# Two chunks' transposes move from DMA to TensorE, and VectorE's order of evictions, masks and statistics changes

### What is the reference?

```python
x = x + 0.5 * ffn(layernorm(x))       # ffn: blocks of 32 on an FP6 grid, times quantized weight, + bias
x = x + attn(layernorm(x))
x = x + 0.5 * ffn(layernorm(x))

def attn(X):                          # 8 heads of 128, S = 2048, D = 1024
    q, k, v = heads(X @ Wq), heads(X @ Wk), heads(X @ Wv)
    scores = einsum('bhnd,bhmd->bhnm', q, k) / sqrt(128)
    ret = einsum('bhnm,bhmd->bhnd', scores * decay, v)   # decay: gamma_h ** (n - m), causal
    ret = (ret - ret.mean(-1)) * rsqrt(ret.var(-1) + 1e-6)
    return silu(X @ W_G) * flat(ret) @ W_O
```

### Which lines change?

Chunk 5's quantized rows and chunk 2's normalized rows are turned by TensorE and copied by ScalarE, and their two DMA transposes go. From chunk 2 on VectorE masks chunk i-1's scores before it evicts f1 of chunk i+3. From chunk 4 to 11 it evicts wo and takes its statistics before the first statistics of chunk i+5. In the written-out part `q2(1)` comes ahead of `st2(4)` and `st1(8)`, `evQ(3)` ahead of `norm(2)`, and GpSimd and SyncE follow the new order.

```diff
-X1_DMA = 5
-T_DMA = 2
+X1_DMA = 6
+T_DMA = 3
-         + ["x0", "w6", "w7", "x1", "x2", "t0", "t1", "k0", "x3", "q0", "x4"]
+         + ["x0", "w6", "w7", "x1", "x2", "t0", "t1", "k0", "x3", "q0", "x4",
+            "x5", "t2"]
...  # prog_sync
-        xdt1(5)
-
-        tt(2)
...
+        xdt2(1)
         tt(4)
-        xdt2(1)
...  # prog_vector
+        mask(2)
         ev1(6)
-        mask(2)
...
         zmul(2)
+        q2(1)
         st2(4)
         st1(8)
-        q2(1)
...
         for i in range(STEADY, NC):
+            mask(i - 1)
             if i + 3 < NC:
                 ev1(i + 3)
-            mask(i - 1)
...
-            if i + 5 < NC:
-                st1(i + 5)
             if i < LATE - 1:
                 evO(i - 2)
                 st3(i - 2)
+            if i + 5 < NC:
+                st1(i + 5)
...  # prog_scalar
         evG(1)
+        xcp(5)
+
+        e.wait_ge(sem["t_v"], 1)
+        turned("t2", tt_sb[0])
...
+        evQ(3)
         norm(2)
-        evQ(3)
...  # prog_tensor, ret(0)
-                e.wait_ge(sem["s_tb"], TURN_NO["x4"] + 1)
+                e.wait_ge(sem["s_tb"], TURN_NO["t2"] + 1)
...
         proj(1, "g")
+        xtr(5)
+        e.wait_ge(sem["s_t"], 3)
+        turn("t2", t_sb)
         proj(0, "v")
...  # prog_gpsimd
+        xd2(1)
         sm2(4)
         sm1(8)
-        xd2(1)
...
+            if i < LATE - 1:
+                sm3(i - 2)
             if i + 5 < NC:
                 sm1(i + 5)
-            if i < LATE - 1:
-                sm3(i - 2)
```

### What does the profiler show before the change?

One profiled execution on the slowest core, in us unless ns is written; L12 is line 12 of the kernel. 1 busy time (PEld: TensorE's weight loads), 2 busy tenths in 40 slices (PEclk: granted clock), 3 DMA queues, 4 the chain that ended last, 5 costly groups with the idle time before them and its releaser, 6 DMA issues.

```text
span 498.2 us, 8192 instructions; the slowest of 8 cores (495.0 to 498.2 us)
## 1 busy us (share of the span) xinstructions
PE 437.1 (88%) x2440; PEld 213.2 (43%) x2440; DVE 346.8 (70%) x656; ACT 189.1 (38%) x268; POOL 256.3 (51%) x328
## 2 busy tenths in 40 slices
PE   0226799869998899999999999999999999999995
PEld 0113354425444445454444444454545454554442
DVE  3887876346888958777776859585865575755772
ACT  1556373134343160605243251616060625524310
POOL 0888774142567455464645464535542625336243
PEclk9999999979999899999999999999999999999999
DMA  7999999985354374466373443434342533435143
GB/s 202 313 180 182 177 158 186 150 116 86 82 90 96 91 181 69 116 85 128 63 139 74 128 86 87 84 76 44 83 91 49 74 77 63 55 73 64 43 149 126
DMA packets 101563, 54.99 MB, mean 110 GB/s; under 512 B 90896, under 2 KB 91152, under 8 KB 101520
## 3 DMA queue, kind: packets, MB, share of 16 engines
q1 hardware_dynamic: 96096, 43.96, 42.5%
q0 software_dynamic: 5280, 10.49, 14.2%
q10 hardware_dynamic: 144, 0.03, 0.0%
HBM read 34.28 MB, written 8.39 MB: 86 GB/s over the span
## 4 chain that ended last, share of the span: by engine, by line
PE 48%; DVE 27%; issue 11%; DMA 6%; POOL 4%; ACT 2%; DVEq 1%; POOLq 0%; ACTq 0%; SPq 0%
PE p L812 44%; DVE arena L435 5%; DMA arena<-arena 5%; DVE arena L445 3%; DVE arena L523 3%; DVE p L420 2%; DVE arena L475 2%; DVE arena L485 2%; DVE arena L504 2%; DVE arena L448 1%; DMA arena<-wf 1%; POOL arena L1096 1%; DVE arena L526 1%; DVE arena L449 1%; PE pstate L902 1%
## 5 line engine op out<-in xcount | busy, mean ns | idle before, releaser
L812 PE MATMUL p<-arena 128*128 128x512 bf16 x1760 | 391.4, 381 | 13.4 <-DMA arena<-arena 8.7
L812 PEld LDWEIGHTS p<-arena 128*128 128x128 bf16 x1760 | 170.5, 98 | 217.7 <-issue 23.9
L435 DVE BATCH_NORM_STATS2 arena<-arena 128x6 f32<-128x512 f32 x96 | 66.4, 692 | 8.7 <-DVE arena L485 2.1
L667 ACT ACTIVATE arena<-arena 128x1024 bf16<-128x1024 f32 x16 | 19.9, 1241 | 127.8 <-POOL arena L1063 127.8
L1103 POOL TENSOR_TENSOR arena<-arena 128x1024 bf16<-128x1024 fp8e4 x16 | 34.3, 2145 | 54.3 <-DVE arena L450 54.3
L679 ACT ACTIVATE arena<-p,arena 128x128 bf16<-128x128 f32 x128 | 46.3, 468 | 26.1 <-POOL arena L1076 26.1
L445 DVE TENSOR_REDUCE arena<-arena 128x32 f32<-128x1024 f32 x29 | 35.3, 1216 | 25.0 <-ACT arena L658 19.0
L514 DVE TENSOR_TENSOR arena<-p,arena 128x1024 bf16<-128x1024 f32 x16 | 19.6, 1222 | 37.9 <-PE p L812 37.6
L1096 POOL TENSOR_TENSOR arena<-arena 128x1024 bf16<-128x1024 fp8e4 x16 | 30.5, 1908 | 29.7 <-DVE arena L450 29.7
L902 PE MATMUL pstate<-arena 128*128 128x128 bf16 x152 | 14.2, 251 | 35.1 <-POOL arena L1039 27.9
L450 DVE SCALAR_TENSOR_TENSOR arena<-arena 128x1024 fp8e4<-128x1024 f32 x29 | 38.7, 1336 | 3.4 <-DVE arena L449 0.5
(11 more groups left out here) (52 smaller groups left out, 397.8 us busy)
## 6 DMA issues: line engine op xcount, KB each, us to landing
arena<-x SPq DMA_DIRECT2D x16, 512.0 KB, 4.4
out<-arena SPq DMA_DIRECT2D x16, 512.0 KB, 2.9
arena<-wf SPq DMA_DIRECT2D x8, 512.0 KB, 11.4
arena<-wk POOLq DMA_DIRECT2D x2, 1024.0 KB, 21.1
arena<-wq POOLq DMA_DIRECT2D x2, 1024.0 KB, 32.2
arena<-wg POOLq DMA_DIRECT2D x2, 1024.0 KB, 40.6
arena<-wv POOLq DMA_DIRECT2D x2, 1024.0 KB, 40.9
arena<-wo POOLq DMA_DIRECT2D x2, 1024.0 KB, 35.6
```

Source lines behind the costliest of these rows:

```text
L435: step(e.bn_stats(bn_ln[:, n, 6 * half:6 * half + 6], x[:, 512 * half:512 * half + 512]))
L812: last = e.matmul(pair[:, half * 512:half * 512 + 512], lhs[:, kc, :], w[:, kc, half * 512:half * 512 + 512], start=(kc == 0), stop=(kc == ...
```

### How fast was the old version?

| what | value |
|---|---|
| time, median of 3 | 500.14 us |
| time of the profiled execution | 500.05 us |
| span of its slowest core | 498.2 us (all cores 495.0 to 498.2) |
| mean granted TensorE clock, by core | 0.984 to 0.990 |
| TensorE busy | 437.1 us (88%) |
| VectorE busy | 346.8 us (70%) |
| GpSimd busy | 256.3 us (51%) |
| ScalarE busy | 189.1 us (38%) |
| TensorE waits for ends of DMA transposes | 8.7 us in 2 waits, the longest 6.1 |
| VectorE masks that TensorE's ret waits for | 3.6 us in 8 waits, the longest 0.8 |
| VectorE evictions of wo that TensorE waits for | 1.5 us in 6 waits, the longest 0.6 |

### What was predicted before the run?

TensorE was taken to bound the loop, and a relay between TensorE and VectorE the start. The terms summed as 500.1 - 7 - 1 - 6.5 = 485.6 us; predicted 486 us, range 482 to 492.

### What happened to the run time?

Change in run time: -2.7%.

The changed kernel takes 487.47 us at the median, against 500.55 us of the kernel before: a ratio of 0.9731 (95% interval 0.9706 to 0.9757), 13.1 us less. The profiled execution took 486.20 us, with core spans of 481.7 to 484.4.

The account below looks back on a forecast made before the run.

Parts of the forecast that it names:

- The start: f1 of chunk 5: its 6.11 us DMA-transpose wait and 2.0 us of clock go, two turns cost about 0.9; minus 7 us.
- The loop: In seven chunks, TensorE's 0.9 us idle behind the mask and evO vanishes, VectorE keeping slack; minus 6.5 us.
- the second term: f2 of chunk 1: earlier `q2(1)` removes its 2.54 us transpose wait and low-clock start, then chunk 3's mask is last; minus 1 us.
- The way named for a slower end: Chunk 1's k and q transposes hold up scores, later first statistics delay VectorE: about 500 us; within 0.5% 0.04, slower 0.02.

### Why was the prediction right, and where it was not?

Forecast were 486 us (482 to 492), measured 487.47. The cause of the gain is waits on TensorE's path that are gone: one in front of f1 of chunk 5 (6.11 us and the low clock behind it; the stretch is 7.65 us shorter) and two in every chunk of the loop (without them a chunk is 0.97 us shorter, seven times). Each was measured alone: with the two turns and all orders old the kernel took 493.63 us against 497.93 of the kernel before on that chip, with the loop's order alone 494.26 against 500.43.

**The start.** Forecast were 7 us from f1 of chunk 5: 6.11 us of waiting for its DMA transpose and 2.0 us of low clock, less 0.9 for two turns. The stretch from chunk 0's scores to chunk 1's fell from 22.85 to 15.20 us (median of eight cores), 7.65 less, and the turns take 0.9 of TensorE ahead of it, 91.52 to 92.41 us on one core: an estimate of 6.75 net. The clock is in it: over 104.49 to 108.50 us the kernel before had a granted clock of 0.50, that is 1.2 GHz, after TensorE had stood still from 98.4 us; over 98.7 to 110.1 us the changed kernel has 1.00, that is 2.4 GHz. With the turns alone the same 15.20 us were measured and no later stage gave any of it back, as forecast. Leaving chunk 2's turn to DMA in the changed kernel made this stretch half a microsecond longer at the median; the turn of chunk 5's rows is the one that counts.

The transpose was slow: issued at 88.77 us, it landed 15.5 us later, and f1 began at 104.49; the median of the eleven transposes of such rows in that trace is 3.1 us. That the traffic of the moment made it slow is likely and not shown. The DMA view of the kernel before, 80 to 106 us, has for each queue the packets, the MB and the share of sixteen engines' time:

```profile
q0 software_dynamic: 1444, 2.85, 69.7%
q1 hardware_dynamic: 3190, 0.86, 46.3%
```

The first carries the weight loads, the second transposes and row loads; their shares sum to 116%, against 56.7% over the whole run. The Trainium skill, DMA: Bandwidth & Descriptors, section Queues, rings and completion order, says that each DMA engine takes turns between the queues it has work for, a packet at a time; both queues had packets under way here, which fits, and no run separates this from other causes. In a run with only the loop's order changed, the eight cores waited 2.8 to 5.8 us and spread from 17.86 to 23.09 us over this stretch. So the 7.65 us is a median and no constant: timed alone, beside a kernel before of 497.9 us, the turns brought 4.3 us (2.9 to 5.7) in the slowest core's time. Why it was less there stays open.

**The loop.** Forecast were 6.5 us: seven chunks at 0.9 us of TensorE idle (which make 6.3). Measured were 6.80, from 188.52 to 181.72 us, a chunk of 25.96 in place of 26.93. The trace has no wait of TensorE over 0.15 us left there. The cause was right, and the size within half a microsecond. What the forecast left out is that the two waits do not add. In the old order, VectorE's evictions and statistics from evV to evO, followed by q, g and v on TensorE, close a round of 26.9 us: in the kernel before, evV begins at 241.32 us, VectorE pauses no longer than 0.24 us until evO ends at 257.36, q, g and v follow from 257.50, and the next evV begins one period later. The exchange of mask and ev1 does not shorten this round; evO ahead of the statistic does. With the mask early and evO put back behind the statistic, the wait for the mask vanished, the wait for evO grew from 0.19 to 0.76 us, and only 0.64 of the 6.80 us were won. With evO early and the mask late, 5.2 us were won. evO ahead of the statistic is the change that counts; the mask brings the last 1.6 us once the round is broken.

**The step that failed** is the second term: 1 us from chunk 1's second quantization done earlier. Its DMA wait of 2.54 us did vanish, and chunk 3's ret began 50.7 us after chunk 1's scores in place of 51.7, the microsecond that was forecast. The earlier mask has its part in it: with the mask alone put back behind ev1 in the loop, whose first mask is chunk 3's, ret began 51.8 us after. But it was not kept: the stretch from chunk 1's scores to chunk 4's went from 73.84 to 74.27 us, 0.4 longer, and with the written-out part's old order of VectorE, ScalarE, GpSimd and SyncE put back alone it was 73.87. VectorE's order on the changed kernel shows where the new wait comes from:

```profile
152.57 1.22 DVE L513 TENSOR_TENSOR arena<-p,arena 128x1024 bf16<-128x1024 f32 x1
...
156.53 2.79 DVE L449 SCALAR_TENSOR_TENSOR arena<-arena 128x1024 fp8e4<-128x1024 f32 x1
...
159.25 1.21 DVE L503 TENSOR_TENSOR arena<-p,arena 128x1024 bf16<-128x1024 f32 x1
```

evV of chunk 3 (L513), then chunk 8's quantization, then the mask of chunk 3 (L503) follow one another on VectorE. Scores of chunk 3 wait 1.32 us for the first and ret 2.84 us for the last. Ahead of evV the same statistics and quantizations stand as before, in another order. The forecast saw that the mask would be last. What it put at nothing is the clock behind the new wait: after these 2.84 us TensorE ran at 1.2 GHz, a granted clock of 0.52 over 160.82 to 164.20 us, and from the start of ret to chunk 4's scores the six cores where this happened took 23.4 to 23.7 us, against 22.2 before. On cores 1 and 3 the clock stayed at 1.00 after the same wait; they took 22.06, and their whole stretch is 72.77 us, 1.07 less than before. With the first orders put back the clock stayed up on one core of eight, and that one took 72.36: at a like clock the new first orders cost 0.4 us, and the clock is worth more than they are. Why it fell on some cores and not on others is not shown.

In the kernel before, the low clock stood behind f2's wait and cost almost nothing, since the mask was nearly last even so:

```profile
163.39 5.15 PE L812 MATMUL p<-arena 128*128 128x512 bf16 x16 [2.54 <-DMA arena<-arena]
166.69 1.21 DVE L504 TENSOR_TENSOR arena<-p,arena 128x1024 bf16<-128x1024 f32 x1
168.37 0.22 PE L853 MATMUL p<-arena 128*128 128x128 bf16 x1
```

The mask ended at 167.90 us, 0.47 before ret; on the changed kernel ret follows its mask by 0.36, so by this estimate a faster f2 would have brought 0.1. The slow matmuls that the forecast names as a cost of f2's wait were hidden there, and the same loss came back behind ret, where nothing hides it.

The stretches behind chunk 0's scores change by -7.65, +0.43, -0.67, +0.67, -6.80 and +0.14 us at their medians, -13.9 together; with the 0.9 of the turns that is -13.0, beside 13.1 measured. That the two come so close is in part luck: the slowest core's time also holds the spread of the cores, several times larger than this difference. The forecast of 486 lay 1.5 us low chiefly through the second term.

The way named for a slower end did not come: the transposes of k and q of chunk 1 kept no one waiting, since the stretch from chunk 0's scores to chunk 1's is 15.20 or 15.21 us on every core, and the later first statistics did not make VectorE late, since a chunk of the loop takes 25.96 us.

### What carries over to other kernels?

Read the waits of a loop as one round: in this one the longest round set the period, and an earlier wait that was taken away came back in a later one. The wait shown as the smaller (0.19 us, evO) held 5.2 of 6.8 us, and the larger (the mask) alone 0.6. In the stretch that VectorE bounds, moving its work about only moved the wait; ask of a moved wait what clock stands behind it, and what had hidden it so far. A transpose that lands late beside bulk loads can be worth turning on TensorE (0.9 us for two here, for 7.65), and its gain must be stated as a spread.

### What did the runs show of the hardware that was not expected?

Some of VectorE's instructions last longer where GpSimd is busy. Chunk 8's quantization took 2.79 us on the changed kernel, where the same instruction in the loop took 1.28. Each core has this one long one, in the kernel before too (2.78 us), and all others of its line, on all cores, took 1.28 to 1.29. On core 5 it began at 155.53 us, and an addition of 128x1024 float32 on GpSimd ran from 154.89 to 157.24. In the loop of the kernel before, a small VectorE operation took 0.59 us while such an addition ran (242.03 to 244.38 us); with the loop mask put back it came after the addition and took 0.24. That may be why the mask put back cost 0.23 us per chunk and not 0.55. The Trainium skill, GPSIMD Engine Reference, section Specifications, says that GpSimd's interfaces to SBUF are shared with VectorE, with contention for some of VectorE's instructions; these rows fit, and the reduction of 128x1024 float32, which took 1.20 to 1.23 us beside an addition or not, shows none. No run here takes the addition away. If it is the cause, about 1.5 us of ret's new wait of 2.84 are its work, an estimate from 2.79 and 1.28.
